# Gating the memory layer's output from PSUM, with its root mean square folded into the next layer norm

## The diff under test

VectorE multiplies each output by the gate straight from PSUM, into `o_all`; ScalarE only squares, into four buffers in place of two; all eight outputs have a bank of their own. The root mean square is no longer divided out. The layer norm of `out * r * gate`, with r one number per token, is that of `out * gate` with eps / r² in place of eps, so `rms_eps` = EPS * (mean square + 1e-6) is added to the variance. The gating and the sums of a group stand in the flow, ahead of the group's first batch. Routing waits for the first gated group, and the shared expert for both.

```diff
+        rms_eps = sb("rms_eps", [P, TILES])
...
-            i = nc.vector.tensor_scalar(var[:, lo:hi], mv[:, lo:hi, 1], EPS, None, ALU.add)
+            if eps is None:
+                i = nc.vector.tensor_scalar(var[:, lo:hi], mv[:, lo:hi, 1], EPS, None, ALU.add)
+            else:
+                i = nc.vector.tensor_tensor(var[:, lo:hi], mv[:, lo:hi, 1], eps[:, lo:hi], ALU.add)
...
-                if n >= 2:
-                    pe.wait_ge(sg("o_read"), n - 1)
-                nc.tensor.matmul(bank[:, n % 2, :], ret[:, g, j * P:(j + 1) * P], par("wo"),
+                nc.tensor.matmul(bank[:, n, :], ret[:, g, j * P:(j + 1) * P], par("wo"),
                                  start=True, stop=True).then_inc(sg("o_done"), 1)
...
-        o_sq = kvq[:, :, :, :].rearrange("p k g n -> p (k g) n")
+        o_sq = big[3][:, 0:4 * SEQ].rearrange("p (k n) -> p k n", k=4)
 
         def post_scalar(act):
             for n in range(GROUPS * TPB):
                 act.wait_ge(sg("o_done"), n + 1)
-                src = bank[:, n % 2, :].rearrange("p (b c) -> p b c", b=B4)
-                nc.scalar.activation(o5[:, g, :, j, :], src, ACT.Identity)
-                if n >= 2:
-                    act.wait_ge(sg("sq_read"), n - 1)
-                nc.scalar.activation(o_sq[:, n % 2, :], bank[:, n % 2, :], ACT.Square).then_inc(sg("o_read"), 1)
+                if n >= 4:
+                    act.wait_ge(sg("sq_read"), n - 3)
+                nc.scalar.activation(o_sq[:, n % 4, :], bank[:, n, :], ACT.Square).then_inc(sg("o_read"), 1)
 
         def post_vector(v):
-            for n in range(GROUPS * TPB):
-                v.wait_ge(sg("o_read"), n + 1)
-                nc.vector.tensor_reduce(s4[:, g, :, j], o_sq[:, n % 2, :].rearrange("p (b c) -> p b c", b=B4),
-                                        AX, ALU.add).then_inc(sg("sq_read"), 1)
-            v.wait_ge(sg("sq_read"), GROUPS * TPB)
-            nc.vector.tensor_scalar(var[:, :], st[:, :, 0], 1.0 / H, 1e-6, ALU.mult, ALU.add).then_inc(sg("var_ready"), 1)
-            n_asked[0] += 1
-            v.wait_ge(sg("rstd_ready"), n_asked[0])
+            def group_gated(g):
+                for j in range(TPB):
+                    n = g * TPB + j
+                    v.wait_ge(sg("o_read"), n + 1)
+                    nc.vector.tensor_tensor(o5[:, g, :, j, :], bank[:, n, :].rearrange("p (b c) -> p b c", b=B4),
+                                            gate5[:, g, :, j, :], ALU.mult).then_inc(sg("o_gated"), 1)
+                    nc.vector.tensor_reduce(s4[:, g, :, j], o_sq[:, n % 4, :].rearrange("p (b c) -> p b c", b=B4),
+                                            AX, ALU.add).then_inc(sg("sq_read"), 1)
+                v.wait_ge(sg("sq_read"), (g + 1) * TPB)
+                four = slice(g * B4 * TPB, (g + 1) * B4 * TPB)
+                vdo(v, nc.vector.tensor_scalar(rms_eps[:, four], rms_eps[:, four], EPS / H, EPS * 1e-6, ALU.mult, ALU.add))
+                v.wait_ge(sg("o_gated"), (g + 1) * TPB)
 
             def gated(b):
-                for t in range(b * TPB, (b + 1) * TPB):
-                    i = nc.vector.scalar_tensor_tensor(o_all[:, t, :], o_all[:, t, :], rstd[:, t:t + 1],
-                                                       gate_t[:, t, :], ALU.mult, ALU.mult)
-                vdo(v, i)
+                if b % B4 == 0:
+                    group_gated(b // B4)
                 stats(v, o_all, b)
...
-        def post_gpsimd(pool):
-            rsqrts(0, TILES, shifts=False)
...
         def route_tensor(pe, n):
-            pe.wait_ge(sg("o_read"), GROUPS * TPB)
+            pe.wait_ge(sg("o_gated"), TPB)
...
         def shared_tensor(pe):
             pe.wait_ge(sg("experts_in"), 32)
+            pe.wait_ge(sg("o_gated"), GROUPS * TPB)
```

More of the change, by code:

```diff
@@ L157, in stats, with moments @@
             vdo(v, i)
-        def moments(v, lo, hi, twice=False):
+        def moments(v, lo, hi, twice=False, eps=None):
             for t in range(lo, hi):
@@ L790, in build @@
         carved[0] = 0
-        o_sq = kvq[:, :, :, :].rearrange("p k g n -> p (k g) n")
+        o_sq = big[3][:, 0:4 * SEQ].rearrange("p (k n) -> p k n", k=4)
         def post_scalar(act):
-            o5 = o_all.rearrange("p (g b j) c -> p g b j c", g=GROUPS, b=B4)
             for n in range(GROUPS * TPB):
-                g, j = divmod(n, TPB)
                 act.wait_ge(sg("o_done"), n + 1)
-                src = bank[:, n % 2, :].rearrange("p (b c) -> p b c", b=B4)
-                nc.scalar.activation(o5[:, g, :, j, :], src, ACT.Identity)
-                if n >= 2:
-                    act.wait_ge(sg("sq_read"), n - 1)
-                nc.scalar.activation(o_sq[:, n % 2, :], bank[:, n % 2, :], ACT.Square).then_inc(sg("o_read"), 1)
@@ L804, in post_vector @@
-        def post_vector(v):
-            s4 = st[:, :, 0].rearrange("p (g b j) -> p g b j", g=GROUPS, b=B4)
-            for n in range(GROUPS * TPB):
-                g, j = divmod(n, TPB)
-                v.wait_ge(sg("o_read"), n + 1)
-                nc.vector.tensor_reduce(s4[:, g, :, j], o_sq[:, n % 2, :].rearrange("p (b c) -> p b c", b=B4),
-                                        AX, ALU.add).then_inc(sg("sq_read"), 1)
-            v.wait_ge(sg("sq_read"), GROUPS * TPB)
-            nc.vector.tensor_scalar(var[:, :], st[:, :, 0], 1.0 / H, 1e-6, ALU.mult, ALU.add).then_inc(sg("var_ready"), 1)
-            n_asked[0] += 1
-            v.wait_ge(sg("rstd_ready"), n_asked[0])
+                if n >= 4:
+                    act.wait_ge(sg("sq_read"), n - 3)
@@ new lines, in post_scalar @@
+                nc.scalar.activation(o_sq[:, n % 4, :], bank[:, n, :], ACT.Square).then_inc(sg("o_read"), 1)
+        def post_vector(v):
+            by_group = lambda a: a.rearrange("p (g b j) c -> p g b j c", g=GROUPS, b=B4)
+            o5, gate5 = by_group(o_all), by_group(gate_t)
+            s4 = rms_eps[:, :].rearrange("p (g b j) -> p g b j", g=GROUPS, b=B4)
+            def group_gated(g):
[10 more added lines that the diff above has]
+                v.wait_ge(sg("o_gated"), (g + 1) * TPB)
@@ L816, in gated @@
             def gated(b):
-                for t in range(b * TPB, (b + 1) * TPB):
-                    i = nc.vector.scalar_tensor_tensor(o_all[:, t, :], o_all[:, t, :], rstd[:, t:t + 1],
-                                                       gate_t[:, t, :], ALU.mult, ALU.mult)
-                vdo(v, i)
+                if b % B4 == 0:
+                    group_gated(b // B4)
                 stats(v, o_all, b)
             flow_vector(v, "memory", o_all, gated, False,
-                        lambda s: route_slot_vector(v, 0, lambda b: None, lambda v, h: None, s), ROUTE_LAG)
@@ L829, in flow_vector @@
-        def flow_vector(v, name, src, finish, twice, follow, lag):
+                        lambda s: route_slot_vector(v, 0, lambda b: None, lambda v, h: None, s), ROUTE_LAG, rms_eps)
+        def flow_vector(v, name, src, finish, twice, follow, lag, eps=None):
             branch, fresh = {}, {}
@@ L835, in flow_vector @@
                     finish(s)
-                    branch[s] = moments(v, s * TPB, (s + 1) * TPB)
+                    branch[s] = moments(v, s * TPB, (s + 1) * TPB, eps=eps)
                 if 0 <= s - 1 < BATCH:
@@ L1787, in _ @@
             recur_gpsimd(pool)
-            post_gpsimd(pool)
             moe0_gpsimd(pool)
```

## The program it belongs to

```python
out = retrieved @ Wo.T
out = out * jax.lax.rsqrt(jnp.mean(out * out, -1, keepdims=True) + 1e-6) * norm_g
gate = hidden @ gW.T + gb
return out * gate
...
x = x + _layernorm(_L0_attn_ref(_layernorm(x, axis=-1), ...), axis=-1)   # eps=1e-05
x = x + _layernorm(_L0_ffn_ref(_layernorm(x, axis=-1), ...), axis=-1)
```

## Where the time went without the edit

| what | value |
|---|---|
| median of 3 runs | 1162.76 us (1162.42 to 1163.83) |
| profiled execution, its own time | 1161.71 us |
| its span in the trace | 1159.9 us |
| mean granted TensorE clock | 0.793 |
| busy: PE / DVE / ACT / POOL | 775.0 / 744.1 / 554.4 / 564.7 us |

### One profiled run, no edit

One profiled execution on the slowest core, in us unless ns is written; L12 is line 12 of the kernel. 1 busy time (PEld: TensorE's weight loads), 2 busy tenths in 40 slices (PEclk: granted clock), 3 DMA queues, 4 the chain that ended last, 5 costly groups with the idle time before them and its releaser, 6 DMA issues.

```text
span 1159.9 us, 16028 instructions
## 1 busy us (share of the span) xinstructions
PE 775.0 (67%) x3624; PEld 431.2 (37%) x3625; DVE 744.1 (64%) x2094; ACT 554.4 (48%) x1281; POOL 564.7 (49%) x616
## 2 busy tenths in 40 slices
PE   3664898348959999435638888888844208999900
PEld 2322565145536666312203333333314205666600
DVE  5577887584513333658749999999969652333363
ACT  1241111473225555236766666666646314555572
POOL 3003332350776054387307666666657477317164
PEclk9695555657979999858869999999975558999955
DMA  9200000000124244410000000000000013324322
GB/s 342 90 1 1 1 0 1 0 1 1 51 80 118 82 114 111 149 32 25 3 1 0 1 1 0 0 0 0 0 0 1 19 52 116 96 79 126 85 75 79
DMA packets 69855, 56.03 MB, mean 48 GB/s; under 512 B 5680, under 2 KB 65072, under 8 KB 69168
## 3 DMA queue, kind: packets, MB, share of 16 engines
q1 hardware_dynamic: 61328, 35.18, 10.1%
q0 software_dynamic: 8192, 16.79, 5.3%
q10 hardware_dynamic: 288, 3.54, 0.7%
HBM read 29.27 MB, written 26.21 MB: 48 GB/s over the span
## 4 chain that ended last, share of the span: by engine, by line
PE 36%; POOL 20%; DVE 18%; issue 15%; ACT 6%; DMA 3%; DVEq 0%; POOLq 0%; SPq 0%; ACTq 0%
PE bank L1222 12%; PE bank L1240 6%; POOL big L1094 5%; POOL sorted_rows L1081 5%; DVE scratch L1547 4%; POOL scratch L1620 3%; PE bank L1232 3%; POOL rstd L182 3%; DVE scratch L1573 2%; PE bank L1638 2%; DVE st L156 2%; PE bank L1217 2%; ACT big L867 2%; PE bank L345 1%; PE bank L359 1%
## 5 line engine op out<-in xcount | busy, mean ns | idle before, releaser
L1620 POOL TENSOR_TENSOR scratch<-scratch 128x512 f32<-128x512 f32 x128 | 162.4, 1269 | 112.0 <-DVE scratch L1547 109.3
L1094 POOL DMA_INDIRECT big<-made_rows,row_of x128 | 125.6, 981 | 181.8 <-DMA made_rows<-scratch 140.9
L1276 DVE TENSOR_TENSOR scratch<-scratch,bank 128x256 f32<-128x256 f32 x160 | 67.4, 421 | 207.5 <-ACT scratch L1258 206.5
L1638 PE MATMUL bank<-scratch,pk 128*128 128x512 f32 x256 | 149.6, 668 | 34.7 <-POOL scratch L1620 23.6
L1222 PE MATMUL bank<-experts_up,scratch 128*128 x320 | 168.9, 610 | 0.0
L1081 POOL DMA_INDIRECT sorted_rows<-big,row_of x128 | 123.6, 966 | 80.8 <-issue 37.8
L1547 DVE TENSOR_TENSOR_SCAN scratch<-bank,scratch 128x512 f32<-128x512 f32 x128 | 156.0, 1219 | 0.5
L182 POOL TENSOR_TENSOR rstd<-var,pow_c 128x4 f32<-128x4 f32 (+1 forms) x73 | 83.9, 1149 | 85.1 <-DVE var L167 52.9
L1258 ACT ACTIVATE scratch<-bank 128x256 f32<-128x256 f32 x160 | 61.5, 384 | 97.7 <-PE bank L1222 97.7
L1596 ACT ACTIVATE scratch<-bank 128x512 f32<-128x512 f32 x128 | 76.2, 595 | 63.3 <-POOL scratch L1620 61.4
L1240 PE MATMUL bank<-experts_down,scratch 128*128 x640 | 98.8, 277 | 0.2
(11 more groups left out here) (259 smaller groups left out, 1469.1 us busy)
## 6 DMA issues: line engine op xcount, KB each, us to landing
scratch<-sorted_rows SPq DMA_DIRECT2D x40, 256.0 KB, 2.9
made_rows<-scratch SPq DMA_DIRECT2D x40, 256.0 KB, 2.2
sorted_rows<-zeros SPq DMA_DIRECT2D x2, 2560.0 KB, 24.8
experts_up<-up ACTq DMA_DIRECT2D x1, 2304.0 KB, 10.3
xres<-x SPq DMA_DIRECT2D x4, 512.0 KB, 9.2
sorted_rows<-big,row_of POOLq DMA_INDIRECT x128, 2.2
big<-made_rows,row_of POOLq DMA_INDIRECT x128, 2.6
experts_up<-up SPq DMA_DIRECT2D x1, 2048.0 KB, 9.0
```

The source lines that it names most:

```text
L1094: nc.gpsimd.indirect_dma_start(dst[k][:, t, :], None, made_d[n][h][:, :], bass.IndirectOffsetOnAxis(ap=row_of[:, k, t:t + 1], axis=0)).the ...
L1620: nc.gpsimd.tensor_tensor(yc[:, s % 4], sta[:, s % 2], cs[:, s % 2], ALU.mult).then_inc(sg("yc_ready"), 1)
L1638: nc.tensor.matmul(bank[:, Y_B, :], ident, yc[:, s % 4], start=(s == 0), stop=(s == STATE - 1)).then_inc(sg("y_summed"), 1)
```

## Measured

Change in run time: -1.2%.

| what | before | after |
|---|---|---|
| median of 4 runs | 1162.61 us (1162.42 to 1163.83) | 1148.99 us (1147.05 to 1149.51) |
| ratio to before | | 0.9878, 95% interval 0.9860 to 0.9895 |
| profiled execution, its own time | 1161.71 us | 1149.17 us |
| its span in the trace | 1159.9 us | 1147.4 us |
| mean granted TensorE clock | 0.793 | 0.798 |

A forecast was written before the change was run, and what follows sets the result against it. One long chain, carried by VectorE through the batches, was taken to set the end. Head 10.7 us plus rhythm 5.8 us, less 5.4 us for the second group, gave 11.1 us: 1151.5 us, range 1147.5 to 1156.0.

The forecast's parts named there:

- The head: First output matmul to batch 0's statistics: first group finished near 210.2 us, statistics start there instead of about 220.9, 10.7 us gained.
- VectorE's price per output: In the head: product from PSUM 0.67 us plus sum 0.69 us, so 1.36 us for each of outputs 1 to 3.
- The rhythm of the batches: Interval between batches' statistics: from 4.83 to 4.0 us, set by ScalarE's normalizations; 5.8 us back over seven intervals.
- The second group in the middle of the flow: Gating and sums of the second group, amid the batches: takes back 4 x 1.36 = 5.4 us.
- All of it reaches the end: Behind the last batch: routing and the shared expert wait for it, so all 11.1 us show at the end.
- The way it could have ended slower: Experts' matmuls: some 28 us at one and a half times the length cost 14 us, about 1166 us; slower 0.04.

## Afterwards

### Why the prediction was right, and which of its terms were off

The change made the kernel 13.6 us faster by the medians (1162.61 to 1148.99 us); 11.1 us and 1151.5 us were forecast, and the range of 1147.5 to 1156.0 held it. The main cause: the stretch from the memory output's first matmul to the first matmul of the shared expert, one chain that VectorE now carries for most of its length, fell from 68.0 to 54.6 us. Runs with parts of the change order the 13.4 us. Folding the root mean square into the eps alone took the stretch to 60.1 us (8.0 us: the wait for GpSimd's power of 5.44 us, and 0.45 of the 1.05 us that each batch's scalings took on the chain). Eight banks on top took it to 58.5 (1.6 us). Gating each output beside its sum, the first group in the head and the second in the middle of the flow, in place of each batch in the flow took it to 55.0 (3.5 us, ScalarE's copies still there). Reading from PSUM without the copies took it to 54.6 (0.4 us). Each of these steps holds up to 0.4 us that comes from the point of the head at which TensorE's granted clock rose from 0.50 to 1.00; with equal first matmul passes they are some 8.4, 1.0, 3.2 and 0.5 us, an estimate.

- **The head, from the first output matmul to the first statistics.** The forecast took it that the two-bank alternation, the copies and the 5.44 us power end with the first group done near 210.2 us in place of 220.9: 10.7 us. That was the mechanism, a little too small: 11.45 us (19.50 to 8.05). About half of the difference is that the second output's square was done 4.1 us after the first matmul started (202.91 to 207.03), where 4.5 were reckoned; four matmul passes took 3.50 us there, and 3.79 in the kernel before, as the granted clock rose from 0.50 to 1.00 some 3.0 us behind the first matmul, and 3.7 before. The change does not reach these passes, so that part is luck. The other half is VectorE's price per output. It was the sum of two durations, 0.67 + 0.69 = 1.36 us, and so 4.08 for outputs 1 to 3; they took 3.68 (207.05 to 210.73), with 1.19 to 1.20 us from one product to the next. The rows below (timeline, kernel after) show why: the record of an instruction is 0.68 us long, but the next one starts 0.60 us after it.

```profile
208.25 0.68 DVE L812 TENSOR_TENSOR big<-bank,big 128x512 f32<-128x512 f32 x1
...
208.85 0.68 DVE L814 TENSOR_REDUCE rms_eps<-big 128x4 f32<-128x512 f32 x1
...
209.44 0.68 DVE L812 TENSOR_TENSOR big<-bank,big 128x512 f32<-128x512 f32 x1
```

- **The rhythm of the batches: the step that was wrong.** The forecast had ScalarE limit the interval at 4.0 us, from eight normalizations of 0.482 us plus part of a copy, and so 5.8 us back over seven intervals. In the kernel after the chain of the flow runs over VectorE, and the interval came out at 3.65 us, from 4.83, and in the later batches at 3.75, from 4.92: the 3.7 us that the forecast had for VectorE alone. (Its 1.15 us for the scalings was the row of the first batch; inside the rhythm they take 1.05 us of the chain, and the rest went as the statistics behind start up to 0.1 us earlier.) ScalarE's eight normalizations are not 3.86 us long when they stand back to back (timeline, kernel after):

```profile
213.97 3.18 ACT L870 ACTIVATE big<-big,shift,rstd 128x128 f32<-128x128 f32 x8 [1.79 <-POOLq L196]
```

  Eight took 3.18 us, 0.40 each. The run with both groups gated ahead of the flow shows the rhythm by itself: its flow took 41.55 us where the kernel before took 48.53, so the rhythm gave 7.0 us and not 5.8. These 7.0 us come from six intervals, some 1.17 each. The seventh, between the statistics of the last two sums, did not shorten: it took 4.37 us in both kernels, and its chain runs over ScalarE, which normalizes the last batch there (1.55 us in each; chain before, then after):

```profile
255.61 0.89 DVE st L156 x4
...
259.98 0.89 DVE st L156 x4
```

```profile
243.67 0.88 DVE st L157 x4
...
248.04 0.88 DVE st L157 x4
```

  So one error, an interval that was too long, was in part offset by another, an interval too many; that the sum came as near as it did owes something to luck.

- **The second group in the middle of the flow.** Forecast as 5.4 us given back, from the same 1.36 us; the run with both groups ahead of the flow shows 5.0 (a flow of 46.55 against 41.55). That place of it is neither gain nor loss: with both groups ahead of the flow the stretch was 54.72 us against 54.60. So the flow gave 7.0 - 5.0 = 2.0 us net, where 0.4 was forecast. With 0.75 us from the head this makes the 13.4 of the stretch out of the forecast 11.1.

- **All of it reaches the end.** It was forecast that routing and the shared expert wait for the last batch. The rest behind the stretch took 890.5 us before and 889.9 after, so in these executions nothing was given back; in the profiled executions of all eight kernels it took 885.9 to 892.2 us.

- **The way it could have ended slower, the experts' matmuls at TensorE's lower granted clock, did not come.** Their group (section 5 of the page after) is as long as before, 168.9 us and 610 ns then:

```profile
L1220 PE MATMUL bank<-experts_up,scratch 128*128 x320 | 168.8, 610 | 0.0
```

  What it would have cost no run here shows.

What the forecast did not name is why the products cost so little beside the sums. With the fold alone VectorE stood 4.2 us in gaps between the sums of the head, waiting for ScalarE, and with eight banks on top still 2.6 us. The products fill such gaps: that is the larger part of the 3.5 us that their place was worth. Another 0.4 is the first round trip through GpSimd, 5.41 us in place of 5.79, which a product in the flow had made longer.

### What to carry to other kernels

Price a row of back-to-back instructions by the distance between their starts, not by the mean duration times the count: here the difference was 0.08 to 0.09 us each. With distances of starts (1.19 us for an output, VectorE's 3.7 us as the interval) and six intervals in place of seven, the forecast's own sum would come to some 13.2 us, an estimate from the rows above, where it had 11.1 and 13.4 were measured. When one engine carries the chain, look for its idle time further up and move its work there; removing ScalarE's copies, 4.8 us of busy time beside that chain, was worth 0.4 us, while moving eight products of 0.6 us from the flow to the sums was worth 3.5. A factor that is the same for all channels of a token, ahead of a layer norm, needs no pass over the data: folded into the eps it took a cross-engine round trip off the chain, the largest part of the gain here (8.0 us).

### What the runs showed of the hardware

The records of instructions that follow each other on ScalarE overlap. Four normalizations of 0.482 us make 1.65 us together, so three overlaps of (4 x 0.482 - 1.65) / 3 = 0.093 us. The Trainium skill, "ScalarE: Activation LUTs", section "What ACT_TABLE_LOAD costs", gives about 93 ns for back-to-back activations; the trace agrees for these. The copies and squares of 128x512 in the kernel before overlap by 0.11 us (records of 0.60, starts 0.49 apart). On VectorE the distance of starts is 0.60 us for records of 0.68, some 0.08 us.

GpSimd's power of four columns takes 1.01 us, or 1.38 when VectorE adds two 128x512 SBUF operands beside it (timeline, kernel after):

```profile
218.01 1.01 POOL L186 TENSOR_TENSOR rstd<-var,pow_c 128x4 f32<-128x4 f32 x1 [2.66 <-DVE var L169]
...
219.31 0.68 DVE L845 TENSOR_TENSOR xres<-xres,big 128x512 f32<-128x512 f32 x1
...
219.47 1.38 POOL L186 TENSOR_TENSOR rstd<-var,pow_c 128x4 f32<-128x4 f32 x1 [0.18 <-DVE var L171]
```

The add starts 0.16 us ahead of the power, and the power is 0.37 us longer. The Trainium skill, "SBUF — State Buffer", section "Who interferes with whom", says that a VectorE instruction with two SBUF inputs contends with a GpSimd instruction that reads SBUF, and that the order of issue decides which one is blocked. The trace agrees that the later one is delayed. The power in the first row ran beside the batch statistics, with one SBUF input, and took 1.01 us; one beside the product that reads a bank, with one SBUF input as well (the product from 225.14 us, the power from 225.31), took 1.01 too. In the steady flow of the kernel after none of this was on the chain. With the fold alone it was, once: the first power took 1.39 us beside a product of two SBUF operands, where it took 1.04 in the kernel before, and the first round trip was 0.34 us longer.
